# Router merged into the sparse attention loop, which is unrolled over three batches in flight

**Profiler page.** How to read it: one execution, slowest core, us unless ns; L and a number is a source line. 1 busy time by engine, 2 the same in 40 slices (tenths; PEclk the granted TensorE clock), 3 DMA queues, 4 the chain that set the end, 5 groups by cost and what they waited for, 6 DMA issues and landing times. The chain is left out here.

```text
span 1809.4 us, 27850 instructions
## 1 busy us (share of the span) xinstructions
PE 1185.1 (65%) x7341; PEld 665.8 (37%) x7384; DVE 1340.4 (74%) x2257; ACT 695.0 (38%) x1691; POOL 576.2 (32%) x824
## 2 busy tenths in 40 slices
PE   0005556477777699966888887489958887803760
PEld 0004444122222233323555553255534554802650
DVE  4798999688888799979899893698756666351442
ACT  0012233499999100010767677345423322200220
POOL 5342222532233000011666677355221110134006
PEclk9998777555555555559999999599989998556995
DMA  3435000111110111112222221410000000024975
GB/s 69 48 67 67 24 24 30 39 35 35 35 32 25 44 46 46 41 41 94 69 56 61 62 53 31 138 49 1 1 1 1 0 0 2 1 70 147 296 238 177
DMA packets 98378, 103.78 MB, mean 57 GB/s; under 512 B 13144, under 2 KB 94296, under 8 KB 98304
## 3 DMA queue, kind: packets, MB, share of 16 engines
q1 hardware_dynamic: 76240, 73.38, 14.9%
q0 software_dynamic: 4656, 12.72, 3.3%
q10 hardware_dynamic: 17408, 16.78, 2.8%
HBM read 68.10 MB, written 34.73 MB: 57 GB/s over the span
## 5 line engine op out<-in xcount | busy, mean ns | idle before, releaser
L887 DVE TENSOR_REDUCE neg_max<-PS 128x256 f32 (+3 forms) x512 | 385.9, 815 | 37.0 <-PE PS L808 34.9
L1333 DVE TENSOR_REDUCE m_q_max<-PS 128x4 f32<-128x512 f32 (+2 forms) x192 | 194.7, 1043 | 27.9 <-PE PS L1059 23.1
L920 ACT ACTIVATE PS<-PS,neg_max 128x384 f32<-128x384 f32 (+2 forms) x384 | 213.2, 559 | 3.2 <-DVE neg_max L887 0.6
L1304 ACT ACTIVATE m_probs<-PS 128x512 int8<-128x512 f32 (+1 forms) x352 | 175.1, 568 | 80.4 <-PE PS L1059 80.3
L1194 POOL CAST m_steps<-m_probs 128x2048 bf16<-128x2048 int8 (+3 forms) x128 | 165.7, 1322 | 117.2 <-ACT m_probs L1304 114.3
L804 PE MATMUL PS<-sa_qk 32*128 32x384 bf16 (+3 forms) x512 | 114.4, 443 | 71.6 <-ACT PS L920 63.0
L1052 PE MATMUL PS<-mq_other,mq_own 128*128 128x256 bf16 (+3 forms) x505 | 103.8, 308 | 51.2 <-DVE m_q_max L1333 39.9
L804 PE MATMUL PS<-sb_qk 32*128 32x256 bf16 (+3 forms) x512 | 114.1, 443 | 8.7 <-DMA sb_qk<-KT 6.2
L932 POOL TENSOR_TENSOR sa_narrow<-sa_narrow 128x256 f32<-128x256 f32 (+2 forms) x192 | 69.2, 360 | 149.7 <-ACT sa_narrow L914 120.3
L1052 PE MATMUL PS<-mk_other,mk_own 128*128 128x256 bf16 (+3 forms) x485 | 108.5, 298 | 10.8 <-ACT m_probs L1304 5.1
L808 PE MATMUL PS<-mask_k,ident 128*128 128x128 bf16 x512 | 101.2, 302 | 0.0
(11 more groups left out here) (437 smaller groups left out, 2663.5 us busy)
## 6 DMA issues: line engine op xcount, KB each, us to landing
e_w<-in_L_ffn_weights SPq DMA_DIRECT2D x64, 192.0 KB, 4.0
YS<-f_zero SPq DMA_DIRECT2D x16, 512.0 KB, 6.6
e_y<-YS ACTq DMA_DIRECT2D x32, 256.0 KB, 4.9
RS<-e_res ACTq DMA_DIRECT2D x32, 256.0 KB, 4.3
sa_qk<-QT SPq DMA_DIRECT2D x32, 128.0 KB, 2.0
sa_qk<-KT SPq DMA_DIRECT2D x32, 128.0 KB, 2.1
sb_qk<-QT SPq DMA_DIRECT2D x32, 128.0 KB, 2.1
sb_qk<-KT SPq DMA_DIRECT2D x32, 128.0 KB, 2.1
```

What stands on the lines that cost most here:

```text
L887: nc.vector.tensor_reduce(out[:, t, bass.ds(b * HG + hg, 1), h:h + 2].rearrange("p g h -> p (g h)"), g.PS[:, 2 * (u % SETS):2 * (u % SETS) ...
L920: last = nc.scalar.activation(bank, bank, ACT.Exp, bias=at(out), accum_out=at(sums))
L1304: nc.scalar.activation(key_tile(probs, h, t)[:, heads[0]:heads[-1] + 1], g.PS[:, WEIGHED + at % 3, 0:len(heads) * w].rearrange("p (n c) -> ...
L1333: v.tensor_reduce(out=q_max[:, half, t, hg * HG + heads[0]:hg * HG + heads[-1] + 1], in_=banks.rearrange("p b (n c) -> p b n c", c=w) if p ...
```

**Old kernel.**

- time, median of 3: 1812.75 us (1805.1 to 1822.34)
- profiled execution: its own time, its span: 1811.21 us, 1809.4 us
- busy share of the span: PE 65%, PEld 37%, DVE 74%, ACT 38%, POOL 32%
- mean granted clock of TensorE: 0.762 of full speed
- sparse attention in the trace: first instruction of the block near 1330.7 us, last near 1531 us
- router's choice in the trace: near 1531 us to near 1592 us

**Computes.**

```python
h = h + _L1_attn_ref(_layernorm(h, axis=-1), Wq, bq, Wk, bk, Wv, bv, Wo, bo)
h = h + _L1_ffn_ref(_layernorm(h, axis=-1), router_w, router_b, weights1, ...)

def _L1_attn_ref(summaries, ...):                  # (8, 512, 256)
    q, k, v = summaries @ Wq + bq, summaries @ Wk + bk, summaries @ Wv + bv
    scores = jnp.einsum('bnd,bmd->bnm', q, k) / math.sqrt(d_)
    scores = scores + causal                       # -inf above the diagonal
    topk_vals, topk_idx = jax.lax.top_k(scores, 8)
    sparse = jnp.full_like(scores, -jnp.inf).at[bi, ri, topk_idx].set(topk_vals)
    return jnp.einsum('bnm,bmd->bnd', softmax(sparse), v) @ Wo + bo

def _L1_ffn_ref(x, ...):                           # x: (4096, 256) after reshape
    routed_idx = jnp.argmax(x @ router_w.T + router_b, axis=-1)
    # y = relu(relu(x @ w1[e] + b1[e]) @ w2[e] + b2[e]) for e = routed_idx
```

**Modification.** Sparse attention and the router's choice become one block, and its loops over batches are unrolled in program order.

- In step s TensorE works on batch s (scores 2 and 3, turned probabilities), on s+1 (turn, queries, scores 0 and 1), on s-1 (weighted sums and projection) and on s-3 (turn and logits of the router). The token buffer Y is three deep, and the score, top and probability buffers are two deep.
- ScalarE copies the scores from PSUM to SBUF and adds the shift; VectorE no longer reads them from PSUM. The mask is added by TensorE, as a product of the identity and a 128x128 mask onto the diagonal block.
- VectorE's chain of a tile is cut in two (largest, kept), and another tile's work lies between the two.
- GpSimd adds the output's bias tile by tile, and works out mean and inverse deviation for the router batch by batch, with three rounds of Newton's method; the all-token moments with ScalarE's square root are gone. The normalised tokens go straight into YA, so GpSimd's copy is gone.
- The choice of the largest logit is made per batch inside the loop.
- After step 7 there is a tail: sums of batch 7, router of 5, projection of 7, router of 6 and 7.

The core of the diff; semaphore names and waits of the same kind elsewhere, the removed lines and the whole of choose_experts (shown above) are left out.

```diff
@@ -1892,362 +1892,391 @@
-def sparse_attention(nc, g):
+def sparse_attention(nc, g, YA, chosen, router_wT, router_b):
...
-        mask = sb("mask", [P, S])
-        Y, yT, qT = sb("Y", [P, 2, TB, E]), sb("yT", [P, 2, EC, S]), sb("qT", [P, 2, EC, S])
+        mask = sb("mask", [P, P])
+        Y, yT, qT = sb("Y", [P, 3, TB, E]), sb("yT", [P, 2, EC, S]), sb("qT", [P, 2, EC, S])
+        sc, left, ex, pr = sb("sc", [P, 2, S]), sb("left", [P, 2, S]), sb("ex", [P, 2, S]), sb("pr", [P, 2, S])
+        top, ntop, total, rec = sb("top", [P, 2, TOPK]), sb("ntop", [P, 2]), sb("total", [P, 2, TB]), sb("rec", [P, 2, TB])
...
+            def bias(b):
+                for t in range(TB):
+                    n = b * TB + t
+                    pool.wait_ge(normed, n + 1)
+                    h = g.H[:, n, :]
+                    nc.gpsimd.tensor_tensor(h, h, g.bo_fold[:], ALU.add).then_inc(biased, 1)
+
+            def scales(b):
+                pool.wait_ge(counted, b * TB + TB)
+                first_scales(nc, pool, norm_chain, g, b, 1, 1, ln)
+                pool.sem_inc(r_scaled, 1)
+
+            bias(0)
+            bias(1)
+            for s in range(END):
+                if 0 <= s - 2 < B:
+                    scales(s - 2)
+                if s + 2 < B:
+                    bias(s + 2)
...
+            def scores(b, t):
+                n, w = b * TB + t, (t + 1) * P
                 pe.wait_ge(q_ready, b * EC + EC)
+                if n > 1:
+                    pe.wait_ge(s_copied, n - 1)
+                out = g.PS[:, 2 + t % 2]
                 for d in range(EC):
+                    nc.tensor.matmul(out[:, 0:w], qT[:, b % 2, d, t * P:w], yT[:, b % 2, d, 0:w], start=(d == 0), stop=False)
+                if n == 0:
+                    pe.wait_ge(masked, 2)
+                nc.tensor.matmul(out[:, t * P:w], g.identf[:], mask[:], start=False, stop=True).then_inc(s_done, 1)
...
+            def turn_routed(b):
+                pe.wait_ge(r_normed, b * TB + TB)
+                pe.wait_ge(added, min(b + 2, B) * TB)
+                for e in range(EC):
+                    for t in range(TB):
+                        last = nc.tensor.transpose(g.PS[:, 6 + e, t * P:(t + 1) * P], YA[:, b * TB + t, e * P:(e + 1) * P],
+                                                   g.identf[:])
+                    last.then_inc(r_turned, 1)
+
+            def logits(b):
+                if b == 0:
+                    pe.wait_ge(w_in, 32)
+                pe.wait_ge(r_copied, b * EC + EC)
+                for t in range(TB):
+                    for e in range(EC):
+                        last = nc.tensor.matmul(g.PS[:, 6, t * EXPERTS:(t + 1) * EXPERTS], rT[:, e, t * P:(t + 1) * P], rw[:, e],
+                                                start=(e == 0), stop=(e == EC - 1))
+                last.then_inc(l_done, 1)
+
+            turn(0)
+            queries(0)
+            scores(0, 0)
+            scores(0, 1)
+            for s in range(B):
+                if s > 0:
+                    weighted(s - 1, 0)
+                scores(s, 2)
+                if s > 0:
+                    weighted(s - 1, 1)
+                if s > 2:
+                    turn_routed(s - 3)
+                turn_probs(s, 0)
+                if s + 1 < B:
+                    turn(s + 1)
+                scores(s, 3)
+                if s > 2:
+                    logits(s - 3)
+                turn_probs(s, 1)
+                if s + 1 < B:
+                    queries(s + 1)
+                if s > 0:
+                    projected(s - 1)
+                turn_probs(s, 2)
+                if s + 1 < B:
+                    scores(s + 1, 0)
+                turn_probs(s, 3)
+                if s + 1 < B:
+                    scores(s + 1, 1)
...
+            for d in range(EC):
+                weighted(B - 1, d)
+            turn_routed(B - 3)
+            logits(B - 3)
             projected(B - 1)
+            turn_routed(B - 2)
+            logits(B - 2)
+            turn_routed(B - 1)
+            logits(B - 1)
...
+            def copy_scores(b, t):
+                n, w = b * TB + t, (t + 1) * P
+                act.wait_ge(s_done, n + 1)
+                act.wait_ge(shifted, b + 1)
+                if n > 1:
+                    act.wait_ge(exped, n - 1)
+                    act.wait_ge(replaced, n - 1)
+                nc.scalar.activation(sc[:, t % 2, 0:w], g.PS[:, 2 + t % 2, 0:w], ACT.Identity, bias=shift[:, b, t:t + 1]
+                                     ).then_inc(s_copied, 1)
...
+            def copy_routed(b):
+                if b > 0:
+                    act.wait_ge(l_done, b)
+                for e in range(EC):
+                    act.wait_ge(r_turned, b * EC + e + 1)
+                    nc.scalar.activation(rT[:, e], g.PS[:, 6 + e, :], ACT.Copy).then_inc(r_copied, 1)
+
+            copy_y(0)
+            copy_queries(0)
+            copy_scores(0, 0)
+            copy_scores(0, 1)
+            for s in range(B):
+                exponentials(s, 0)
+                exponentials(s, 1)
+                if s > 0:
+                    copy_weighted(s - 1, 0)
+                copy_scores(s, 2)
+                if s > 0:
+                    copy_weighted(s - 1, 1)
+                exponentials(s, 2)
+                if s > 2:
+                    copy_routed(s - 3)
+                copy_probs(s, 0)
+                if s + 1 < B:
+                    copy_y(s + 1)
+                copy_scores(s, 3)
+                exponentials(s, 3)
+                copy_probs(s, 1)
+                if s + 1 < B:
+                    copy_queries(s + 1)
+                copy_probs(s, 2)
+                if s + 1 < B:
+                    copy_scores(s + 1, 0)
+                copy_probs(s, 3)
+                if s + 1 < B:
+                    copy_scores(s + 1, 1)
+            for d in range(EC):
+                copy_weighted(B - 1, d)
+            copy_routed(B - 3)
+            copy_routed(B - 2)
+            copy_routed(B - 1)
...
+            def largest(b, t):
+                n, w, half = b * TB + t, (t + 1) * P, t % 2
+                dve.wait_ge(s_copied, n + 1)
+                nc.vector.max(out=top[:, half], in_=sc[:, half, 0:w]).then_inc(topped, 1)
+                dve.wait_ge(topped, n + 1)
+                if n > 1:
+                    dve.wait_ge(exped, n - 1)
+                nc.vector.tensor_single_scalar(ntop[:, half:half + 1], top[:, half, 0:1], -1.0, ALU.mult).then_inc(top_ready, 1)
+                nc.vector.match_replace(out=left[:, half, 0:w], in_to_replace=top[:, half], in_values=sc[:, half, 0:w],
+                                        imm_value=GONE).then_inc(replaced, 1)
+
+            def kept(b, t):
+                n, w, half = b * TB + t, (t + 1) * P, t % 2
+                dve.wait_ge(exped, n + 1)
+                dve.wait_ge(replaced, n + 1)
+                if n > 1:
+                    dve.wait_ge(p_turned, n - 1)
+                nc.vector.scalar_tensor_tensor(out=pr[:, half, 0:w], in0=left[:, half, 0:w], scalar=GONE / 2,
+                                               in1=ex[:, half, 0:w], op0=ALU.is_lt, op1=ALU.mult,
+                                               accum_out=total[:, b % 2, t:t + 1]).then_inc(p_ready, 1)
...
+            def routed(b):
+                dve.wait_ge(r_scaled, b + 1)
+                for t in range(TB):
+                    n = b * TB + t
+                    normalise(nc, g, YA[:, n, :], n).then_inc(r_normed, 1)
+
+            picks = Steps(dve, picked)
...
+            def pick(b):
+                if b == 0:
+                    dve.wait_ge(w_in, 32)
+                    dve.wait_ge(numbered, 1)
+                    picks.link(nc.vector.tensor_copy(left_over[:], number[:]))
+                full = [P, TB, EXPERTS]
+                dve.wait_ge(l_done, b + 1)
+                nc.vector.tensor_tensor(logit[:], g.PS[:, 6, 0:TB * EXPERTS].rearrange("p (t x) -> p t x", t=TB),
+                                        rb[:].unsqueeze(1).broadcast_to(full), ALU.add).then_inc(l_read, 1)
+                dve.wait_ge(l_read, b + 1)
+                picks.link(nc.vector.tensor_reduce(best[:], logit[:], AX, ALU.max))
+                picks.link(nc.vector.tensor_tensor(logit[:], logit[:], best[:].unsqueeze(2).broadcast_to(full), ALU.is_ge))
+                picks.link(nc.vector.tensor_tensor(logit[:], logit[:], left_over[:].unsqueeze(1).broadcast_to(full), ALU.mult))
+                picks.link(nc.vector.tensor_reduce(first[:], logit[:], AX, ALU.max))
+                picks.link(nc.vector.tensor_tensor(chosen[:, :, b * TB:(b + 1) * TB].rearrange("p x t -> p t x"), logit[:],
+                                                   first[:].unsqueeze(2).broadcast_to(full), ALU.is_equal))
+
+            norms(0)
+            norms(1)
+            for s in range(B):
+                largest(s, 0)
+                largest(s, 1)
+                kept(s, 0)
+                largest(s, 2)
```

(180 more changed lines are left out.)

125 lines of the change are left out of this document (15 added, 110 removed).

**Effect.** The kernel now needs 3.1% less time.

The changed kernel takes 1758.91 us, median of 4 (1754.98 to 1760.93), against 1814.64 us, median of 4 (1805.1 to 1822.34), for the kernel before: ratio 0.9693, 95% interval 0.9642 to 0.9743.

What follows compares the result with a forecast made beforehand. TensorE was to bound the loop narrowly, at 22.5 us a step. Prologue 12.5, step 0 about 15, steps 1 and 2 about 20 each, five full steps 112.5, tail 33: 213 us for 261; 45 us taken, 1768 us, range 1750 to 1790.

Steps and rivals of the forecast that it cites:

- Total: First normalisation to end of router's block: 213 us in place of 261, 48 saved; 45 us taken as likeliest, 1768 us.
- TensorE as the limit of the loop: Per step of the merged loop: TensorE 19.0 - 1.7 + 3.7 = 21.0 us, staying the limit narrowly.
- The hand-over gaps: Per full step of the loop: small gaps between engines bring TensorE's 21.0 us to 22.5 us.
- couplings between four engines: In the loop: couplings between four in-order engines may cost a microsecond or so a step; hence 45 us, not 48.
- Where the gain would lie: Attention and router: the router's 51 us at half clock vanish into the loop; the steps themselves hardly shorten.
- The lower clock behind the hole: Eight query products behind TensorE's 4.21 us wait take 5.40 us, the first at lower clock; 1.7 us lost there.
- VectorE: too high: Per step: VectorE loses the scores' read from PSUM, gains the router's normalisation and choice, some 18 us.
- The tail: After the full steps: last batch's projection, scales, normalising, turning, logits and choice, partly at lower clock, about 33 us.
- The way to the other side: GpSimd's operations and waits slow VectorE: full steps 34 us, stretch about 285 us, kernel 1837 us; slower by over 1% 0.02.

**Why the prediction was right in its total and wrong in two of its terms.**

**The main cause.** The 56.6 us between the first normalisation and the last choice of expert (260.6 us before, 204.0 us after) are three parts of TensorE's time. First, a hole of 4.2 us in each step of about 23.7 us: ScalarE ran its instructions in program order and stood in front of exponentials whose input VectorE made late, with the copy that TensorE needed behind them. In the step looked at ScalarE stood 4.74 us, and 2.16 us of VectorE's lateness came from one operation that took 2.57 us in place of 0.41 us while GpSimd added the bias; no run takes that away alone. Moving the copy alone ahead in the old kernel took attention from 200.2 to 172.8 us, 27.4 us, and the kernel to 0.983 of its time. Second, the clock in the router's own block, which stood at 0.50: keeping TensorE busy through the wait ahead of it, on top of the moved copy, took the block from 60.4 to 41.9 us, 18.5 us. The filler was enough, but it is not the only thing that decides: with the router put back behind the new loop the block ran at 0.93 without it and took 42.6 us, and why is open. Third, the overlap of the router with attention proper, the rest: the two edits together leave 214.4 us, the changed kernel has 204.0 us, 10.4 us. This part rests on the traces; the kernels' ratios, 0.9733 (0.9692 to 0.9774) and 0.9693 (0.9642 to 0.9743), are too near each other to show it. The three do not add up exactly (56.3 us of 56.6 us) because the marks come from different executions. That the changed kernel draws the same parts from the same causes is inferred from this agreement and from its own trace, in which the hole and the block at half clock are gone.

**Total.** Forecast 1768 us with a range of 1750 to 1790 us, measured 1758.91 us. The stretch was put at 213 us and took 204.0 us.

**TensorE as the limit of the loop: right.** Its work was put at 21.0 us a step from its share before, 1.7 us of lower clock less, and 3.7 us of mask, transposes and logits more. Full steps took 20.8 to 21.9 us, and TensorE was busy 62.76 of 62.76 us in three of them. That the sum met the 20.9 us a step of these three is in part luck. The old step's work at full clock was put at 19.0 - 1.7 = 17.3 us, the share of a stretch that holds shorter steps too; with the copy moved ahead TensorE was busy 72.11 us in four steps, 18.0 us each. What was added then cost 2.9 us and not 3.7 us. With each mask product issued four times a step took 23.8 us, and the stretch 23.3 us more.

**The hand-over gaps: wrong.** 1.5 us a step were added for gaps between engines, which made 22.5 us. In the full steps there were none. Together with shorter early steps (steps 1 and 2 took 17.9 and 19.3 us, by the reciprocals of the sums that end them, and not 20 us each) the eight steps took 157.6 us, from 1341.6 to 1499.2 us, and not 167.5 us. These 9.9 us are the error of the sum, 9 us, of which the longer tail took 1.1 us back. The further microseconds kept back for couplings between four engines, 45 us in place of 48 us, were wrong in the same way.

**Where the gain would lie: wrong in part.** The prediction put it on the router's 51 us at half clock and said that the steps themselves hardly shorten. They shortened by some 2.8 us, from 23.7 to 20.9 us, although the router's work filled a good part of what had been freed. With the router put back behind the new loop the steps took 19.3 us and attention 171.8 us in place of 200.2 us: half of the gain is attention's own.

**The lower clock behind the hole: right.** 1.7 us a step were put down to it; with the copy moved ahead the eight query products took 3.70 us in place of 5.40 us, and the clock of full steps went from 0.93 to 1.00. The Trainium skill, "TensorE: Matmul & The Clock Gate", section "What's actually happening", says that the array runs at 1.2 GHz after idling and at 2.4 GHz once it has been busy. The steps agree. The router's block as it was does not, by that sentence alone: its granted clock was 0.50, which is 1.2 GHz, with TensorE busy for 24 us on end (in the kernel with the moved copy, where the block is the old one). The same batches ran at 1.00 when TensorE had been kept busy ahead of them, and at 0.93 with the router put back behind the new loop, after TensorE had idled 11.17 us. The measurement decides: in two of the three traces in which TensorE had idled ahead of the block, the block's own work did not bring the clock back.

**VectorE: too high, without effect.** 18 us a step were forecast; 47.85 us in 62.76 us are 16.0 us a step of 20.9 us. With the scores read by VectorE again it was busy 58.90 of 63.63 us, 19.6 us a step, and the stretch took 203.8 us, the same as 204.0 us: VectorE could take on 3.7 us a step, at the price of short waits of TensorE for it (1.6 us in three steps), and this part of the change brought nothing.

**The tail: right.** 33 us were forecast, 34.1 us taken, 17.8 of them for the last two batches' router in single file (from 1515.53 us on). The timeline of the changed kernel's tail:

```profile
1499.22 4.58 PE L2003 MATMUL PS<-t_pT,t_Y 128*128 128x512 f32 x16 [0.69 <-ACT t_pT L2117]
...
1505.47 1.97 PE L2035 MATMUL PS<-t_rw,t_rT 128*128 128x32 f32 x16 [0.80 <-ACT t_rT L2132]
...
1515.53 1.09 PE L2025 MATMUL PS<-identf,YA 128*128 128x128 f32 x8 [2.52 <-DVE YA L244]
...
1517.42 3.46 PE L2035 MATMUL PS<-t_rw,t_rT 128*128 128x32 f32 x16 [0.80 <-ACT t_rT L2132]
...
1524.72 1.97 PE L2025 MATMUL PS<-identf,YA 128*128 128x128 f32 x8 [3.84 <-DVE YA L244]
...
1527.37 3.62 PE L2035 MATMUL PS<-t_rw,t_rT 128*128 128x32 f32 x16 [0.69 <-ACT t_rT L2132]
...
1532.65 0.71 DVE L2248 TENSOR_TENSOR chosen<-t_logit,t_first 128x128 bf16<-128x128 f32 x1
```

L2003 are the last weighted sums, L2035 the logits of batches 5, 6 and 7, and L2248 the last choice of an expert. The logits of batch 5 take 1.97 us; those of 6 and 7, behind waits of 2.52 and 3.84 us ahead of their transposes (L2025), take 3.46 and 3.62 us, as long as at the clock of 0.50 in the old block.

**The way to the other side: not taken.** It was that GpSimd's small operations and the waits between engines slow VectorE until the full steps take 34 us each; none took over 21.9 us. GpSimd's additions do slow VectorE, but in the changed kernel by 0.5 us at a time (0.93 us for an operation that takes 0.41 us alone), and VectorE had 5 us of slack a step.

**What to carry to other kernels.**

Where an engine of a tuned loop shows one wait per step, look at what stands ahead of the releasing instruction in the releaser's own queue: moving one instruction there was worth 27.4 us, half of what the rewrite was (56.6 us). Price a merged stage by its work at full clock in the trace, and ask how much of its old cost was a low clock that a little filler work would have lifted. Where the work of a step fills one engine, as TensorE was filled here (62.76 of 62.76 us), a sum needs no gaps on top; with the router's work taken out again a wait of 0.67 us a step came back.

**What the runs showed of the hardware.**

- The router's block, the same instructions, ran at a granted clock of 0.50 in two traces (60.4 us) and at 0.93 and 1.00 in two others (42.6 and 41.9 us). In one of the fast two TensorE had idled 11.17 us before it, against 11.16 us in the slow ones; why the clock rose there was not settled. In the other, TensorE had worked through that time.
- One VectorE operation with two SBUF inputs took 2.57 us instead of 0.41 us in the kernel before, while GpSimd's addition of 2.37 us ran. With four short additions in its place, two such operations a step took about 0.94 us each, and four normalisations 2.2 us for 1.4 us. The Trainium skill, "SBUF — State Buffer", section "Who interferes with whom", says that a VectorE instruction with two SBUF inputs contends with a GpSimd instruction that reads SBUF, and that the shared ports are an exclusive lock. The trace agrees for the operation of 2.57 us: it began 0.08 us behind GpSimd's addition and ended 0.28 us behind its end.
